# Linear attention in a larger kernel: elu as one maximum, inverses by logarithm and exponential, gate and residual folded into the output projection

## The chip, the core and the metric

The kernel runs on one core of one Trainium2 chip. The core has a matrix engine (PE), a vector engine (DVE), an activation engine (ACT), GpSimd (POOL) and a queue that issues transfers (SP). They run side by side, each through its own list of instructions in order, and wait for one another at semaphores. The time is the device time of one launch in microseconds (us). A median of several launches is compared.

## What is computed

The whole kernel is two layers: attention with wide heads, a token mix, differential attention and the mix again; then linear attention with an MLP, a mixture of experts, masked attention and the same experts. Only the linear attention (`_L1_attn_a_ref`) is touched by the change. There are 4 sequences of 512 tokens with 128 channels. `x` is the residual, and every convolution is over three neighbouring tokens of one channel:

```python
x = x + _dwconv(x, cpe1)
shortcut = x
xn = _ln(x, norm1)
act_res = silu(xn @ actp_w + actp_b)
xi = silu(_dwconv(xn @ in_w + in_b, dwc))
qk = xi @ qk_w + qk_b
q = elu(qk[..., :c]) + 1.0
k = elu(qk[..., c:]) + 1.0
z = 1.0 / (einsum('bhnd,bhmd->bhnm', qh, k_mean) + 1e-06)
kv = einsum('bhnd,bhne->bhde', k_rope, vh) * (1.0 / n)
attn = einsum('bhnd,bhde->bhne', q_rope, kv) * z
attn = attn + _dwconv(xi, lepe)
x = shortcut + attn * act_res @ out_w + out_b
x = x + _dwconv(x, cpe2)
return x + gelu(_ln(x, norm2) @ fc1_w + fc1_b) @ fc2_w + fc2_b
```

## The kernel before

Activations lie with the 128 channels on the partitions and the tokens along the free axis; `ch(t, c)` is piece c of buffer t, the 128x512 f32 values of sequence c (T = 512, B = 4, P = 128). PSUM has 8 banks of that size: `bankA[c]` are 0 to 3, `bankB[c]` 4 to 7. The functions `lin_pe`, `lin_act`, `lin_dve` and `lin_pool` hold the stage's program for each engine, written out by hand. Each is a row of loops over the four pieces, and nothing but these loops and the semaphores sets the order. `link` makes DVE wait for its own last result before it goes on. In order, the stage does this:

- layer norm 5 (`ln_pe`, `ln_act`, `ln_dve`), the first convolution (`conv_dve`: one operation at L304, one at L305, one at L306), layer norm 6;
- the projections to `XIL` and to the gate (L1536, L1537), ACT's `Identity` (L1613), ACT's four `Silu` of `GATE` (L1616), DVE's convolution, ACT's four `Silu` of `XI` (L1619);
- q and k (L1541, L1542). elu(t) + 1 is min(t, 0) on DVE (L1664), exponential on ACT (L1622, L1624), max(t, 0) on DVE (L1665), and the sum of both (L1670, L1671). L1672 sums k over the tokens and L1673 spreads the sum over a 128x128 block matrix `mats`;
- PE multiplies q with `mats` for the denominators (L1545) and turns k with the rotation (L1547); ACT fetches both (L1627, L1629). PE transposes `XI` (L1553), ACT fetches it (L1632), PE makes `kv` (L1559). DVE takes the reciprocals of the denominators (L1677), masks `kv` (L1680), PE rotates it (L1565), DVE copies it (L1684), PE makes the numerators (L1569);
- DVE multiplies by the reciprocal (L1689), adds the `lepe` convolution (L1691), multiplies by the gate (L1692); PE projects (L1572); DVE adds the bias and the residual `X1` (L1695) and convolves (L304 to L306);
- layer norm 7 (L244, square, L249, logarithm L266, exponential L272), and the MLP (L1581, L1639, L1587).

POOL computes the whole `lepe` convolution beside this (L1711 to L1718). ACT's functions come in tables; where the next function needs another one, an ACT_TABLE_LOAD stands before it in ACT's list.

## Time and profile before

| | |
|---|---|
| median of 3 runs | 1971.19 us (1965.56 to 1975.57) |
| the profiled execution | 1967.34 us |
| its span in the trace | 1965.4 us |
| DVE busy | 1259.5 us (64%) |
| PE busy | 1716.4 us (87%) |
| ACT busy | 1033.5 us (53%) |
| POOL busy | 753.7 us (38%) |

The span is what the trace shows of the execution, and nearly all of its time. Shares are averages over stages that have different limits; the stage of the change lies between about 990 and 1141 us of the trace and has to be read by itself. PEclk is the granted clock of PE as a share of 2.4 GHz, so 0.50 is the lower of its two levels, 1.2 GHz.

### The profile page before, as it was taken

To read this page: it belongs to the slowest core of one execution; us is meant where nothing else is said; L and a number is where in the kernel's file an instruction comes from. 1 tells how busy PE (TensorE), PEld (TensorE's weight loads), DVE (VectorE), ACT (ScalarE), POOL (GpSimd) and SP (SyncE) were. 2 spreads that over 40 slices of the span, in tenths; PEclk is the share of its full clock that TensorE was granted. 3 is DMA by queue.
4 is the path that set the end of the run, shared out by engine and by line. 5 is a ranking of instruction groups with operands and counts; after the bars stand their busy time and mean duration, and the time that the engine had idled before them with its cause. 6 is when DMAs were issued, how large, how long until landed. Compare 5 with 4: busy or idle time off the path is not lost.

```text
span 1965.4 us, 29603 instructions
## 1 busy us (share of the span) xinstructions
PE 1716.4 (87%) x10788; PEld 671.5 (34%) x10898; DVE 1259.5 (64%) x1628; ACT 1033.5 (53%) x1448; POOL 753.7 (38%) x885
## 2 busy tenths in 40 slices
PE   5999999998579899999666869999979997699998
PEld 2343444433222222222224334444422222344443
DVE  4677766772578898995459345555558981455554
ACT  5456655554557677777662433333437775332332
POOL 1577777777030111111005025555521110355554
PEclk9899999999879999999778879999978998799999
DMA  5011100101133321111000001101113110011101
GB/s 227 2 24 24 25 24 13 24 24 31 59 116 126 97 61 51 58 55 33 6 1 0 0 29 33 33 32 41 51 58 108 59 50 20 31 31 37 32 32 32
DMA packets 74506, 87.77 MB, mean 45 GB/s; under 512 B 27432, under 2 KB 50352, under 8 KB 74128
## 3 DMA queue, kind: packets, MB, share of 16 engines
q1 hardware_dynamic: 74384, 86.13, 14.2%
q8 instruction: 78, 1.28, 0.3%
q14 instruction: 44, 0.36, 0.1%
HBM read 64.34 MB, written 21.11 MB: 43 GB/s over the span
## 4 chain that ended last, share of the span: by engine, by line
PE 35%; issue 21%; POOL 16%; DVE 12%; ACT 6%; SPq 5%; DMA 4%; POOLq 1%; DVEq 0%; ACTq 0%
POOL arena L1972 13%; PE ps L449 4%; DVE mx_n L1275 3%; PE ps L1168 3%; PE ps L428 2%; DMA rsum_n<-sq 2%; PE ps L1152 2%; PE ps L1140 2%; PE ps L244 2%; PE ps L427 2%; PE ps L488 2%; PE ps L1183 2%; PE ps L487 1%; DVE mx L638 1%; POOL std L1345 1%
## 5 line engine op out<-in xcount | busy, mean ns | idle before, releaser
L1275 DVE TENSOR_REDUCE mx_n<-ps 128x2 f32<-128x1024 f32 x384 | 453.5, 1213 | 55.6 <-PE ps L1140 53.3
L1972 POOL TENSOR_TENSOR arena<-pbuf 128x512 bf16<-128x512 f32 x256 | 291.0, 1138 | 273.2 <-DVE pbuf L1916 273.1
L1858 ACT ACTIVATE pbuf<-ps 128x512 f32<-128x512 f32 x256 | 152.8, 597 | 379.4 <-PE ps L1783 369.5
L786 POOL TENSOR_TENSOR arena<-pbuf 128x512 bf16<-128x512 f32 x256 | 266.6, 1054 | 133.6 <-ACT pbuf L597 133.6
L1916 DVE TENSOR_TENSOR pbuf<-pbuf,ps 128x512 f32<-128x512 f32 x256 | 175.1, 684 | 211.6 <-PE ps L1783 168.7
L1262 ACT ACTIVATE pbuf<-ps 128x1024 f32<-128x1024 f32 x258 | 263.3, 1026 | 81.8 <-PE ps L1152 72.0
L1783 PE MATMUL ps<-arena,moe 128*128 128x512 bf16 (+1 forms) x753 | 286.7, 381 | 1.0
L597 ACT ACTIVATE pbuf<-ps 128x512 f32<-128x512 f32 x256 | 151.7, 596 | 181.9 <-PE ps L488 180.6
L638 DVE TENSOR_REDUCE mx<-ps 128x1 f32<-128x512 f32 x256 | 174.0, 686 | 112.8 <-PE ps L428 110.9
L1140 PE MATMUL ps<-arena 50*128 50x512 bf16 x768 | 155.0, 400 | 21.3 <-DVE mx_n L1275 9.6
L1168 PE MATMUL ps<-pbuf,arena 128*32 128x256 f32 x2064 | 168.0, 399 | 4.3 <-ACT sq L1236 4.1
L1152 PE MATMUL ps<-arena 58*128 58x512 bf16 x768 | 152.4, 394 | 15.7 <-DVE mx_n L1275 14.4
L1262 ACT ACTIVATE arena<-ps 128x1024 f32<-128x1024 f32 x126 | 128.7, 1026 | 41.9 <-PE ps L1152 37.1
L1373 POOL TENSOR_SCALAR shift_n<-mx_n 128x16 bf16<-128x16 f32 x48 | 12.8, 267 | 348.4 <-DVE mx_n L1275 348.4
L1781 PE MATMUL ps<-std,moe 128*128 128x512 bf16 x250 | 97.8, 391 | 15.7 <-DVE arena L1894 15.3
L1783 PEld LDWEIGHTS ps<-arena,moe 128*128 128x128 bf16 x768 | 75.2, 98 | 101.0 <-issue 3.0
L428 PE MATMUL ps<-arena 66*128 66x512 bf16 x256 | 100.1, 391 | 10.0 <-issue 5.4
L1781 PE MATMUL ps<-pbuf,moe 128*128 128x512 bf16 x254 | 98.8, 389 | 4.5 <-POOL arena L1972 4.3
L1782 PE MATMUL ps<-xn,moe 128*128 (+1 forms) x253 | 99.3, 392 | 1.1 <-issue 0.5
L1781 PE MATMUL ps<-xn,moe 128*128 (+1 forms) x246 | 96.1, 391 | 4.5 <-DVE pbuf L1916 4.2
L488 PE MATMUL ps<-arena 66*128 66x512 bf16 x256 | 97.5, 381 | 1.7 <-ACT pbuf L597 0.6
L1782 PE MATMUL ps<-std,moe 128*128 128x512 bf16 x251 | 98.0, 391 | 0.4
(248 smaller groups left out, 2661.2 us busy)
## 6 DMA issues: line engine op xcount, KB each, us to landing
arena<-e_w SPq DMA_DIRECT2D x64, 256.0 KB, 3.2
arena<-n_q SPq DMA_DIRECT2D x96, 96.0 KB
arena<-n_k SPq DMA_DIRECT2D x96, 96.0 KB
std<-a_rec SPq DMA_DIRECT2D x32, 256.0 KB, 3.9
moe<-moe_w SPq DMA_DIRECT2D x1, 6144.0 KB, 23.9
std<-n_rec SPq DMA_DIRECT2D x24, 256.0 KB
n_q<-arena SPq DMA_DIRECT2D x8, 384.0 KB, 3.1
n_k<-arena SPq DMA_DIRECT2D x8, 384.0 KB, 3.1
```

The lines of the kernel that those rows point to most:

```text
L638: nc.vector.reduce_max(mx[:, i * HH + h:i * HH + h + 1], score[n % 2], AX.X).then_inc(sem("a_max"), 1)
L786: nc.gpsimd.tensor_tensor(p_low[n % P_SLOTS], p_all[n % P_SLOTS], parts(p_all[n % P_SLOTS])[:, :, 1], ALU.subtract).then_inc(sem("a_rest"), 1)
L1140: last = nc.tensor.matmul(bank[:, j, :], qs[m][r, p, i * P:(i + 1) * P], ks[m][r, p, :], start=True, stop=True)
L1152: last = nc.tensor.matmul(bank[:, j, :], ks[m][r, p, i * P:(i + 1) * P], qs[m][r, p, :], start=True, stop=True)
L1168: last = nc.tensor.matmul(n_o[32 * h:32 * h + 32, q], vn[g % 4][:, i, h, :], self.weights(g, i)[:, h, q], start=(i == 0 and g % 2 == 0 and ...
L1262: nc.scalar.activation(self.weights(g, i)[:, 2 * p:2 * p + 2, :], self.slot("a", n), ACT.Exp, scale=D8 ** -0.5) \
L1275: nc.vector.reduce_max(mx_n[:, g % 2, at:at + 2], self.slot("d", n), AX.X).then_inc(self.s("max"), 1)
L1781: nc.tensor.matmul(bank, expert(kind, e, f, 1), hi, start=start, stop=False)
L1782: nc.tensor.matmul(bank, expert(kind, e, f, 0), hi, start=False, stop=False)
L1783: return nc.tensor.matmul(bank, expert(kind, e, f, 1), lo, start=False, stop=stop)
L1916: nc.vector.tensor_tensor(hid[n % 4], gate_sb[n % 4], u_bank[n % 2], ALU.mult) \
L1972: nc.gpsimd.tensor_tensor(hid_rest[n % 4], hid[n % 4], parts(hid[n % 4])[:, :, 1], ALU.subtract) \
```

## The change

Seven edits are made, all in the four functions of the stage.

1. elu(t) + 1 is now max(t + 1, exp(min(t, 0))): one `scalar_tensor_tensor` reads the PSUM bank and the exponential. For q, the negative part is now made by ACT (`Relu` of -t, then `Exp` with scale -1); DVE makes it for k only. All of k is projected into bankA ahead of all of q into bankB.
2. The four `Silu` of `XI` come ahead of those of `GATE`.
3. The denominators are fetched by `Ln` and inverted by `Exp` with scale -1, both on ACT. The reciprocal on DVE is gone.
4. The gate is multiplied into the inverse (DVE) and into `lepe` (POOL). PE then projects `lepe` x gate and the gated numerators into the same bank, one after the other.
5. The residual `X1` is added by PE too, as a product with the identity into that bank; ACT adds `out_b` as it fetches the bank.
6. POOL makes pieces 0 and 1 of `lepe`; DVE makes pieces 2 and 3, with `conv_dve`.
7. Five tiny operations on constants stand before layer norm 5 on DVE, where two stood behind it.

The core of the diff (the lines left out are removals named above, and the numbering of `l_tap`):

```diff
@@ -1534,42 +1534,62 @@
...
-                nc.tensor.matmul(bankA[c], w("m_qk", 0, P), ch(XI, c), start=True, stop=True).then_inc(sem("l_q"), 1)
-                nc.tensor.matmul(bankB[c], w("m_qk", P, P), ch(XI, c), start=True, stop=True).then_inc(sem("l_k"), 1)
+            for c in range(B):
+                pe.wait_ge(sem("l_silu"), c + 1)
+                nc.tensor.matmul(bankA[c], w("m_qk", P, P), ch(XI, c), start=True, stop=True).then_inc(sem("l_qk"), 1)
+            for c in range(B):
+                pe.wait_ge(sem("l_silu"), B + c + 1)
+                nc.tensor.matmul(bankB[c], w("m_qk", 0, P), ch(XI, c), start=True, stop=True).then_inc(sem("l_qk"), 1)
...
+            den(0)
+            den(1)
+            kv(0)
+            den(2)
+            kv(1)
+            den(3)
+            kv(2)
+            kv(3)
             for c in range(B):
                 pe.wait_ge(sem("l_kvset"), c + 1)
                 nc.tensor.matmul(bankB[c][:, 0:P], k("rope"), sub(kvs, c), start=True, stop=True) \
                     .then_inc(sem("l_rkv"), 1)
+
+            for c in range(B):
+                pe.wait_ge(sem("l_dn"), c + 1)
+                nc.tensor.matmul(bankA[c], k("ident"), ch(X1, c), start=True, stop=False)
             for c in range(B):
                 pe.wait_ge(sem("l_rkvset"), c + 1)
                 nc.tensor.matmul(bankB[c], sub(rkv, c), ch(QF, c), start=True, stop=True).then_inc(sem("l_num"), 1)
             for c in range(B):
+                pe.wait_ge(sem("l_lg"), c + 1)
+                nc.tensor.matmul(bankA[c], w("m_out"), ch(XN, c), start=False, stop=False)
                 pe.wait_ge(sem("l_gated"), c + 1)
-                nc.tensor.matmul(bankA[c], w("m_out"), ch(EQ, c), start=True, stop=True).then_inc(sem("l_out"), 1)
+                nc.tensor.matmul(bankA[c], w("m_out"), ch(EQ, c), start=False, stop=True).then_inc(sem("l_out"), 1)
...
+                act.wait_ge(sem("l_qk"), B + c + 1)
+                act.wait_ge(sem("l_signs"), 1)
+                nc.scalar.activation(ch(EQ, c), bankB[c], ACT.Relu, bias=less_q, scale=-1.0).then_inc(sem("l_relu"), 1)
+                act.wait_ge(sem("l_relu"), c + 1)
+                nc.scalar.activation(ch(EQ, c), ch(EQ, c), ACT.Exp, scale=-1.0).then_inc(sem("l_exp"), 1)
+                act.wait_ge(sem("l_kt"), c + 1)
+                nc.scalar.activation(ch(KT, c), bankA[c], ACT.Copy).then_inc(sem("l_tokens"), 1)
...
-                nc.scalar.activation(ch(XIL, c), bankA[c], ACT.Identity, bias=v("tiny")).then_inc(sem("l_dn"), 1)
...
+                nc.scalar.activation(ch(XIL, c), bankA[c], ACT.Ln, bias=v("tiny")).then_inc(sem("l_dn"), 1)
+            for c in range(B):
+                act.wait_ge(sem("l_dn"), c + 1)
+                nc.scalar.activation(ch(XIL, c), ch(XIL, c), ACT.Exp, scale=-1.0).then_inc(sem("l_inv"), 1)
+            for c in range(B):
+                act.wait_ge(sem("l_out"), c + 1)
+                nc.scalar.activation(ch(EK, c), bankA[c], ACT.Identity, bias=v("out_b")).then_inc(sem("l_xo"), 1)
...
+                link(dve, nc.vector.scalar_tensor_tensor(ch(KF, c), bankA[c], more_k, ch(EK, c), ALU.add, ALU.max))
...
-                nc.vector.reciprocal(ch(XIL, c), ch(XIL, c)).then_inc(sem("l_inv"), 1)
+                dve.wait_ge(sem("l_exp"), B + c + 1)
+                nc.vector.scalar_tensor_tensor(ch(QF, c), bankB[c], more_q, ch(EQ, c), ALU.add, ALU.max) \
+                    .then_inc(sem("l_qf"), 1)
+            conv_dve(dve, XN, XI, 2, "lepe_w1", "lepe_w0", "lepe_w2", "lepe_b").then_inc(sem("l_lepe"), 1)
...
+            conv_dve(dve, XN, XI, 3, "lepe_w1", "lepe_w0", "lepe_w2", "lepe_b").then_inc(sem("l_lepe"), 1)
...
+                nc.vector.tensor_tensor(ch(XIL, c), ch(XIL, c), ch(GATE, c), ALU.mult).then_inc(sem("l_ig"), 1)
...
-                nc.vector.tensor_tensor(ch(EQ, c), ch(EQ, c), ch(GATE, c), ALU.mult).then_inc(sem("l_gated"), 1)
-            for c in range(B):
-                dve.wait_ge(sem("l_out"), c + 1)
-                link(dve, nc.vector.scalar_tensor_tensor(ch(EK, c), bankA[c], v("out_b"), ch(X1, c), ALU.add, ALU.add))
+                nc.vector.tensor_tensor(ch(EQ, c), bankB[c], ch(XIL, c), ALU.mult).then_inc(sem("l_gated"), 1)
+            for c in range(B):
+                dve.wait_ge(sem("l_xo"), c + 1)
...
+                pool.wait_ge(sem("l_silu"), B + c + 1)
+                nc.gpsimd.tensor_tensor(ch(XN, c), ch(XN, c), ch(GATE, c), ALU.mult).then_inc(sem("l_lg"), 1)
```

How this changes each engine's list is seen at three places. `arena`, `u_buf`, `pbuf` and `parts_out` are the buffers' homes in SBUF, `ps` is PSUM, and L numbers behind the change are those of the changed kernel.

ACT before, from the gate to the transposed tokens (the pairs L1627 and L1629 come three times more):

```order
L1616 ACT_TABLE_LOAD
L1616 ACTIVATE arena<-ps,vsb 128x512 x4
L1619 ACTIVATE arena<-arena 128x512 x4
L1622 ACT_TABLE_LOAD
L1622 ACTIVATE u_buf<-u_buf 128x512
L1624 ACTIVATE u_buf<-u_buf 128x512
...
L1627 ACTIVATE arena<-ps,vsb 128x512
L1629 ACTIVATE parts_out<-ps 128x512
...
L1632 ACTIVATE pbuf<-ps 128x512 x4
```

ACT in the changed kernel, the same stretch and on to the output (L1647, L1649 and L1651 come three times more):

```order
L1636 ACT_TABLE_LOAD
L1636 ACTIVATE arena<-arena 128x512 x4
L1639 ACTIVATE arena<-ps,vsb 128x512 x4
L1642 ACT_TABLE_LOAD
L1642 ACTIVATE u_buf<-u_buf 128x512 x4
L1647 ACTIVATE u_buf<-ps,small 128x512
L1649 ACTIVATE u_buf<-u_buf 128x512
L1651 ACTIVATE parts_out<-ps 128x512
...
L1654 ACTIVATE pbuf<-ps 128x512 x4
L1658 ACT_TABLE_LOAD
L1658 ACTIVATE arena<-ps,vsb 128x512 x4
L1661 ACT_TABLE_LOAD
L1661 ACTIVATE arena<-arena 128x512 x4
L1664 ACTIVATE u_buf<-ps,vsb 128x512 x4
```

The `Silu` of `XI` (L1636) has moved ahead of the gate's (L1639). Two loads have been added, for the `Ln` and the `Exp` of the inverses, and none before `Relu` (L1647).

DVE in the changed kernel, from the last piece's k to the gated numerators:

```order
L1704 SCALAR_TENSOR_TENSOR pbuf<-ps,small,u_buf 128x512
L1705 TENSOR_REDUCE small<-pbuf 128x1
L1706 TENSOR_SCALAR sq<-ksb,small 128x128
L1710 SCALAR_TENSOR_TENSOR arena<-ps,small,u_buf 128x512 x4
L304 TENSOR_SCALAR arena<-arena,vsb 128x512
...
L1715 SCALAR_TENSOR_TENSOR sq<-ps,ksb 128x128 x4
L304 TENSOR_SCALAR arena<-arena,vsb 128x512
...
L1720 COPY std<-ps 128x128 x4
L1723 TENSOR_TENSOR arena<-arena 128x512 x4
L1727 TENSOR_TENSOR u_buf<-ps,arena 128x512 x4
```

Where `L1677 RECIPROCAL` stood four times, there is now one `lepe` convolution (L304 to L306) ahead of the masking of `kv` (L1715) and one behind it, ahead of the copies (L1720).

PE in the changed kernel, from `kv` of the last piece to the output projections:

```order
L1564 MATMUL ps<-pbuf,parts_out 128x128 x8
L1579 MATMUL ps<-sq,ksb 128x128 x4
L1584 MATMUL ps<-arena,ksb 128x512 x4
L1587 MATMUL ps<-arena,std 128x512 x4
L1590 MATMUL ps<-arena,wsb 128x512
L1592 MATMUL ps<-u_buf,wsb 128x512
```

Four products with the identity (L1584) now stand between the rotation of `kv` and the numerators (L1587), and each piece's projection (L1592) has a second one ahead of it (L1590).

## Rows read from the trace of the kernel before

**Rows 1.** The page: span, and shares of the chain that ended last.

```profile
span 1965.4 us, 29603 instructions
PE 35%; issue 21%; POOL 16%; DVE 12%; ACT 6%; SPq 5%; DMA 4%; POOLq 1%; DVEq 0%; ACTq 0%
```

**Rows 2.** Stretches: length, busy of PE, PEld, DVE, ACT, POOL, PEclk, DMA.

```profile
990.00:1141.00 151.00, 107.63 (x259) 48.45 (x257) 88.60 (x126) 67.09 (x100) 28.37 (x20) 0.81 0.00 0
1028.00:1033.00 5.00, 5.00 (x7) 2.12 (x8) 2.77 (x4) 3.81 (x6) 4.82 (x4) 0.54 0.00 0
...
1079.00:1090.00 11.00, 7.39 (x8) 2.14 (x9) 9.09 (x14) 1.79 (x3) 0.00 (x0) 0.56 0.00 0
1104.00:1130.00 26.00, 26.00 (x62) 11.54 (x61) 2.89 (x4) 10.61 (x16) 0.00 (x0) 0.99 0.00 0
```

**Rows 3.** The chain that ended last, in the stage: start, us, what.

```profile
996.70 0.16 DVE vsb L1652
...
1051.89 12.89 DVE arena L1677 x4
...
1105.52 0.86 PE ps L1581 x2
```

**Rows 4.** Timeline of ACT: start, us, what, idle before it and its releaser.

```profile
1022.82 0.69 ACT L1613 ACTIVATE arena<-ps,vsb 128x512 f32<-128x512 f32 x1 [1.03 <-PE ps L1536]
...
1024.82 2.42 ACT L1616 ACTIVATE arena<-ps,vsb 128x512 f32<-128x512 f32 x4
1027.12 2.20 ACT L1619 ACTIVATE arena<-arena 128x512 f32<-128x512 f32 x4
1029.33 1.28 ACT L1622 ACT_TABLE_LOAD   x1
1030.71 0.63 ACT L1622 ACTIVATE u_buf<-u_buf 128x512 f32<-128x512 f32 x1
...
1054.49 2.06 ACT L1632 ACTIVATE pbuf<-ps 128x512 f32<-128x512 f32 x4
1081.82 0.60 ACT L262 ACTIVATE sq<-ps 128x512 f32<-128x512 f32 x1 [25.27 <-PE ps L244]
...
1097.85 2.19 ACT L272 ACTIVATE sq<-sq 128x512 f32<-128x512 f32 x4
```

**Rows 5.** Timeline of PE.

```profile
1027.82 2.08 PE L1541 MATMUL ps<-arena,wsb 128*128 128x512 f32 x2 [4.17 <-ACT arena L1619]
...
1053.79 1.91 PE L1553 MATMUL ps<-ksb,arena 128*128 128x128 f32 x16
1055.54 3.74 PE L1559 MATMUL ps<-pbuf,parts_out 128*128 128x128 f32 x32
...
1088.50 2.07 PE L244 MATMUL ps<-arena,ksb 128*128 128x512 f32 x2 [0.74 <-DVE arena L306]
1090.36 5.45 PE L249 MATMUL ps<-sq,ksb 128*128 128x512 f32 x8
```

**Rows 6.** Timeline of DVE.

```profile
1035.06 0.74 DVE L1665 TENSOR_SCALAR pbuf<-ps,vsb 128x512 f32<-128x512 f32 x1
...
1042.30 0.69 DVE L1672 TENSOR_REDUCE small<-pbuf 128x1 f32<-128x512 f32 x1
...
1045.27 1.24 DVE L1673 TENSOR_SCALAR sq<-ksb,small 128x128 f32<-128x128 f32 x1
...
1065.82 1.57 DVE L1684 COPY std<-ps 128x128 f32<-128x128 f32 x4 [0.30 <-PE ps L1565]
1068.87 0.69 DVE L1689 TENSOR_TENSOR u_buf<-ps,arena 128x512 f32<-128x512 f32 x1 [1.48 <-PE ps L1569]
...
1077.10 0.74 DVE L1695 SCALAR_TENSOR_TENSOR u_buf<-ps,vsb,arena 128x512 f32<-128x512 f32 x1
...
1079.91 0.75 DVE L1695 SCALAR_TENSOR_TENSOR u_buf<-ps,vsb,arena 128x512 f32<-128x512 f32 x1
```

**Rows 7.** Timeline of POOL.

```profile
1045.16 1.26 POOL L1714 TENSOR_TENSOR arena<-arena,xn 128x511 f32<-128x511 f32 x1
```

More of the change, by code:

```diff
@@ L1611, in lin_act @@
             for c in range(B):
-                act.wait_ge(sem("l_in"), c + 1)
+                act.wait_ge(sem("l_in"), 2 * c + 1)
                 nc.scalar.activation(ch(XIL, c), bankA[c], ACT.Identity, bias=v("in_b")).then_inc(sem("l_xil"), 1)
             for c in range(B):
-                act.wait_ge(sem("l_actp"), c + 1)
-                nc.scalar.activation(ch(GATE, c), bankB[c], ACT.Silu, bias=v("actp_b")).then_inc(sem("l_gate"), 1)
+                act.wait_ge(sem("l_conv"), c + 1)
@@ L1617, in lin_act @@
+                nc.scalar.activation(ch(XI, c), ch(XI, c), ACT.Silu).then_inc(sem("l_silu"), 1)
             for c in range(B):
-                act.wait_ge(sem("l_conv"), c + 1)
-                nc.scalar.activation(ch(XI, c), ch(XI, c), ACT.Silu).then_inc(sem("l_xi"), 1)
+                act.wait_ge(sem("l_in"), 2 * c + 2)
+                nc.scalar.activation(ch(GATE, c), bankB[c], ACT.Silu, bias=v("actp_b")).then_inc(sem("l_silu"), 1)
             for c in range(B):
-                act.wait_ge(sem("l_neg"), 2 * c + 1)
@@ L1661, in lin_dve @@
             for c in range(B):
-                for bank, low, high, bias, ready in ((bankA[c], EQ, QF, "q_b", "l_q"), (bankB[c], EK, KF, "k_b", "l_k")):
-                    dve.wait_ge(sem(ready), c + 1)
-                    nc.vector.tensor_scalar(ch(low, c), bank, v(bias), 0.0, ALU.add, ALU.min).then_inc(sem("l_neg"), 1)
-                    nc.vector.tensor_scalar(ch(high, c), bank, v(bias), 0.0, ALU.add, ALU.max) \
-                        .then_inc(sem("l_pos"), 1)
+                dve.wait_ge(sem("l_qk"), c + 1)
+                nc.vector.tensor_scalar(ch(EK, c), bankA[c], v("k_b"), 0.0, ALU.add, ALU.min).then_inc(sem("l_neg"), 1)
             for c in range(B):
-                dve.wait_ge(sem("l_pos"), 2 * c + 2)
-                dve.wait_ge(sem("l_exp"), 2 * c + 2)
-                nc.vector.tensor_tensor(ch(QF, c), ch(QF, c), ch(EQ, c), ALU.add)
-                link(dve, nc.vector.tensor_tensor(ch(KF, c), ch(KF, c), ch(EK, c), ALU.add))
+                dve.wait_ge(sem("l_exp"), c + 1)
+                link(dve, nc.vector.scalar_tensor_tensor(ch(KF, c), bankA[c], more_k, ch(EK, c), ALU.add, ALU.max))
                 link(dve, nc.vector.reduce_sum(small[:, 30 + c:31 + c], ch(KF, c), AX.X))
@@ L1705, in lin_pool @@
         def lin_pool(pool):
-            for c in range(B):
-                pool.wait_ge(sem("l_xi"), c + 1)
-                pool.wait_ge(sem("l_actp"), c + 1)
+            for c in range(2):
+                pool.wait_ge(sem("l_silu"), c + 1)
+                pool.wait_ge(sem("l_in"), 2 * c + 2)
                 d, s, t = ch(XN, c), ch(XI, c), ch(xn, c)
```

49 lines of the change are left out of this document (27 added, 22 removed).

## Prediction

> **What bounds the kernel now.** The page comes first: it gives the span and says that the chain that ended last runs over all engines, with DVE at 12% of it [rows 1]. PE is 87% busy over the whole, so shares say little about one stage. Next the stretches. In the stage of the change, 151 us long, no engine fills its time: PE is busy for 107.63, DVE for 88.60, ACT for 67.09, and DMA for nothing [rows 2]. A stage like that is a ladder of hand-overs, and a saved microsecond counts only if it stands on the ladder. So the chain itself comes next. It runs through DVE for nearly the whole middle of the stage. Its largest piece by far is the four reciprocals, 12.89 us, while PE and ACT have nothing [rows 3]. The timelines give the rungs [rows 4 to 6]: PE's first q product starts at 1027.82, the reciprocals at 1051.8 (with 12.98 us of their own, of which the chain has 12.89), the four masks of `kv` at 1064.7, L1689 at 1068.87, L1695 at 1077.10, and the last centring product of layer norm 7 at 1088.50. From the first to the last of these are 60.7 us. I lay out the changed stage on the same rungs, counting from that first product (call it zero).
>
> **Ahead of zero.** The constants now stand where DVE waits for ACT in layer norm 5. The two behind it stood on the chain, 0.16 us each with their hops [rows 3]: 0.3 us gained. `Silu` of `XI` came behind four of the gate, and 1027.12 - 1024.82 = 2.3 us lie between the two starts [rows 4]. The convolutions end at 1026.3, so only the fourth `Silu` could still wait, and PE's first product needs only the first: 2.3 us gained. Together 2.6.
>
> **Zero to the last q.** Before, 24.0 us (1051.8 - 1027.82): sixteen DVE operations at 0.74 us, 0.66 from start to start, then four rounds of two sums, one reduction of 0.69 and the block [rows 6]. After: the products come with a low clock at first, as now (the first takes 2.08 [rows 5], PEclk is 0.54 over 1028 to 1033 [rows 2]), the fourth ends at about 6.1. DVE's fourth minimum ends at 6.8. ACT has the four `Silu` of `XI` and of the gate (4.6), a load of 1.28 and the first exponential of 0.63 [rows 4] behind it by 5.9, so DVE starts k's first maximum at 6.8. A round is 0.75 (priced as L1695, the same kind of operation on a bank), 0.72 and 0.2, so 1.7, and the fourth ends at 13.6. For q, ACT goes through `Relu` (0.60, as the `Square` on a bank), `Exp` (0.63) and the copy of the turned k (0.60) for each piece [rows 4]. The first copy needs the first block and four turns of 1.05 to 1.9, and ends near 10.4. With 1.85 a round, q's fourth exponential ends at 15.4 and DVE's last maximum at 16.2. The three others are hidden in ACT's rounds. 16.2 against 24.0: 7.8 gained.
>
> **To the masks.** Before, 12.9: PE's work on `kv` is hidden behind the reciprocals. After, nothing hides it: the last piece's transposes (a quarter of 1.91), four denominator products of 0.86 [rows 3] and 32 `kv` records in 3.74 [rows 5] run end to end, 7.7, plus a hop: `kv` is whole at 24.1. 7.9 against 12.9: 5.0 gained. Beside it, ACT does `Ln` and `Exp`. The fourth denominator leaves PE at 22.0; `Ln` 0.69, a load of 1.28 and four `Exp` in 2.19 [rows 4] end at 26.3, and the first inverse is there at 24.7. DVE reaches the first one at 27.9, so both loads cost nothing as long as PE and DVE are no faster than this; without the cover they would cost 2.6. DVE's `lepe` piece 2 (2.03, the 2.81 between two L1695 less the first of the four operations [rows 6]) falls into its wait for `kv`.
>
> **To the first gated numerator.** Before, 4.2 (1068.87 - 1064.7). After: the last mask 0.2, `lepe` piece 3 2.03, four copies 1.57 [rows 6], four products of inverse and gate at 0.6 (as L1689, 0.69 with overlap): 6.2, so 30.3. PE's identity products (4 x 0.86) end at 28.9, the first numerator at 29.9, just in time. 2.0 lost. POOL's product with the gate is done before it for pieces 0 to 2, and piece 3 long before PE wants it.
>
> **To the first piece out.** Before, 8.2 (1077.10 - 1068.87), three operations a piece. After, numerators come every 0.86, so DVE is done at 33.2, but PE can start the two projections only behind the fourth numerator; the first bank is whole at 34.2, ACT's `Identity` takes 0.69 [rows 4], DVE convolves from 35.0. 4.7 against 8.2: 3.5 gained.
>
> **To layer norm 7.** Before, 11.4 (1088.50 - 1077.10), four times 2.81. After, four times 2.03 and a hop, 8.3: 3.1 gained. Behind that nothing changes in kind.
>
> **The sum.** 2.6 + 7.8 + 5.0 - 2.0 + 3.5 + 3.1 = 20.0. Two prices are not in it. First, DVE and POOL get in each other's way. L1673 took 1.24 us, and its end (1046.51) is that of POOL's L1714 (1046.42) [rows 6, 7]; on a 128x128 operation that otherwise takes some 0.3 this is 0.9 of waiting. In the changed kernel POOL works on its two pieces and the first two gate products until about zero + 16, beside all four of DVE's k rounds. Bounds: none, or four such waits (3.8); I take 1.0, since two of them were in the old ladder too. Second, the clock. The old ladder hid the low clock of `kv` behind the reciprocals; the new one doesn't. If PE is low in that stretch for 3 us, it costs 1.5; if it stays high in layer norm 7, where it was 0.56 [rows 2] and its last centring took 2.07 and four L249 5.45 [rows 5], it gives 2.7 back at most (1.05 for the one, 1.6 for the waits of `Ln` behind the others). I take 1.0 lost. So the gain is **18 us**. Against the profiled execution itself that is 1967.3 - 18 = 1949.3; the median of the runs shown is 3.9 above it, so for a median I forecast 1971.2 - 18 = **1953 us**.
>
> The Trainium skill, in "SBUF — State Buffer", section "Who interferes with whom", says that VectorE and GpSimd lock a port pair for a whole instruction, and that VectorE takes it with two SBUF inputs or in a two-port mode (`tensor_scalar` among them), but not for a reduction. That fits L1673's wait. By this rule only the block operation of each k round is open to it (the maximum reads a bank), where the row alone would put all three operations of a round at risk. With half of the open ones hit by 0.9, the sum would be 20.0 - 1.0 - 1.8 = 17.2 by the rule and 20.0 - 1.0 - 5.4 = 13.6 by the row.
>
> **Rivals.** *ACT is the bound* (9%). Edits 1, 3 and 5 give ACT 4 `Relu`, 8 operations for the inverses instead of 4, and the last addition. For it: q's exponentials already end behind k's rounds (15.4 against 13.6), and each piece's copy of k sits between two of them. Against it: ACT idles for 25.27 us at one stretch now [rows 4]. If each of the four rounds loses another 1.3 to the queue, and both added loads and one more `Identity` come onto the ladder (2.6 + 0.7), the gain is 18 - 5.2 - 3.3 = 9.5, so 1962: under what a measurement of this kernel tells from no change, which is about 0.5%, or 9.9 us. The Trainium skill, in "ScalarE: Activation LUTs", section "Rules for kernel authors", wants `relu`, `max` and `add` on VectorE; no row before has ACT and DVE doing the same operation on the same bank, though `Identity` with a bias (0.69) is no slower than L1695 (0.74).
>
> *The clock stays high* (6%): PE has fewer gaps, and neither the first products (1.8 less until DVE can start; 0.9 of it counts) nor `kv` nor layer norm 7 meet the low clock: 20 - 1 + 0.9 + 2.7 = 22.6, so 1948.6.
>
> *Slower* (4%): the low clock holds. The new ladder leans on PE four products more in a row. If PE stays at 1.2 GHz from zero to the end of the MLP, the products on the ladder double (7.2 for denominators and `kv`, 5.8 where two projections a piece take 3.4 and outrun the 2.03 of a convolution, some 5 elsewhere), which eats the 18. Then the 26 us of the MLP, now at 0.99 [rows 2], take 26 more: 1971 + 26 = 1997. It decides once more than some 10 us of the MLP run low. Against it: before, the clock was at 0.99 for the MLP although it was at 0.56 just ahead of layer norm 7 [rows 2].
>
> *The change hardly shows* (7%): DVE and POOL collide four times and ACT's rounds slip by 1 us, so 18 - 2.8 - 4 = 11, and the runs' own spread (1965.6 to 1975.6) swallows part of it.
>
> The forecast has the rest, 74%, with a gain of 13 to 22 and a time of 1949 to 1958. **Range:** up to ACT's case, down to the high clock and 4 us more for the spread of medians: 1944 to 1963. Faster by over 0.5%: the forecast, the high clock and a third to a half of the two weak cases, 0.85; within 0.5%: 0.11; slower: 0.04.
>
> **What would show it.** The first q or k product about 2.6 us earlier against layer norm 5; the distance from there to the last L244 of layer norm 7 about 45 us instead of 60.7; no idle DVE of more than 4 us in it except ahead of the first k maximum and the first mask; both added table loads ending before DVE wants the inverse; `kv`'s last record some 8 us after q's last maximum; and from layer norm 7 on, the same distances as before. The prediction is wrong if any stage outside this one changes its length by more than a few microseconds, if DVE waits for an inverse, or if the first convolution of the output starts later than zero + 38.

## Result

The changed kernel is faster: 1945.49 us median of 4 runs (1943.88 to 1952.02) against 1970.93 (4 runs, 1965.56 to 1975.57). The ratio is 0.9885, with a 95% interval of 0.9858 to 0.9911, so 17.5 to 28 us of 1970.9. Forecast were 1953 in a range of 1944 to 1963, a gain of 18, with 74% on 1949 to 1958. So the median lies in the range and below the part of it that had most of the weight.

The span, from the page of the changed kernel:

```profile
span 1942.1 us, 29731 instructions
```

The span went down by 23.3 us (1965.4 to 1942.1). To see where, I marked both traces at four instructions of PE: the first product of the stage's input projection (L1536, "P"), the first q or k product (the prediction's zero, "Z"), the last centring product of layer norm 7 (L244, "C") and the first fc1 product ("F"). Each distance is the difference of two starts in PE's timeline.

```
            P to Z   Z to C   C to F   P to F
before       13.72    60.68    11.41    85.81
changed      10.45    43.36     8.86    62.67
```

23.1 us of the 23.3 lie between P and F. Ahead of P the changed run is 2.4 us later (1016.50 against 1014.10) and behind F 2.5 us shorter, in code that the change leaves alone, but for the constants. These do what they should: from DVE's first scaling of layer norm 5 to its first convolution are 2.40 us (996.98 to 999.38), where they were 2.77 (994.12 to 996.89).

The rungs in PE's timeline after the change, from the first k product to layer norm 7 ([rows 5] are those of before; each f32 product of the program stands as two records):

```profile
1026.95 3.70 PE L1540 MATMUL ps<-arena,wsb 128*128 128x512 f32 x8 [1.86 <-ACT arena L1636]
1030.49 3.60 PE L1543 MATMUL ps<-arena,wsb 128*128 128x512 f32 x8
...
1044.64 1.88 PE L1559 MATMUL ps<-arena,sq 128*128 128x512 f32 x4
...
1052.54 3.60 PE L1584 MATMUL ps<-arena,ksb 128*128 128x512 f32 x8
1055.98 3.60 PE L1587 MATMUL ps<-arena,std 128*128 128x512 f32 x8
1059.41 1.02 PE L1590 MATMUL ps<-arena,wsb 128*128 128x512 f32 x2
...
1070.31 1.12 PE L244 MATMUL ps<-arena,ksb 128*128 128x512 f32 x2 [0.90 <-DVE arena L306]
1071.27 3.60 PE L249 MATMUL ps<-sq,ksb 128*128 128x512 f32 x8
```

Two things are to be seen. From 1044.64 to 1066 PE has no gap: where it used to wait behind the reciprocals it now sets when the first output is ready. From there on it is DVE's four convolutions (1062.05 to 1070.26) that the last centring waits for. And PE is fast almost everywhere: four k products (eight records) in 3.70 us, where the first q product alone took 2.08, and the four L249 in 3.60 instead of 5.45 [rows 5]. The stretches say the same (columns as in [rows 2]):

```profile
990.00:1118.00 128.00, 102.66 (x282) 47.42 (x280) 65.93 (x106) 75.92 (x113) 17.62 (x14) 0.93 0.00 1
...
1044.00:1060.00 16.00, 16.00 (x72) 9.87 (x71) 10.98 (x23) 8.78 (x13) 2.53 (x2) 1.00 0.00 1
1084.00:1110.00 26.00, 26.00 (x61) 11.40 (x60) 2.89 (x4) 10.59 (x16) 0.00 (x0) 0.99 0.00 1
```

PE is busy for all of the 16 us from 1044 on, and PEclk of the stage is 0.93 instead of 0.81. The Trainium skill ("TensorE: Matmul & The Clock Gate", Part 1) says that activity lifts PE's clock from 1.2 to 2.4 GHz; these rows agree, 0.81 with PE busy for 107.63 of 151 us before and 0.93 with 102.66 of 128 now.

DVE's timeline, from k's minima to the first convolution of the output:

```profile
1028.34 3.10 DVE L1700 TENSOR_SCALAR u_buf<-ps,vsb 128x512 f32<-128x512 f32 x4
1033.36 0.75 DVE L1704 SCALAR_TENSOR_TENSOR pbuf<-ps,small,u_buf 128x512 f32<-128x512 f32 x1 [1.92 <-ACT u_buf L1642]
...
1036.57 0.83 DVE L1706 TENSOR_SCALAR sq<-ksb,small 128x128 f32<-128x128 f32 x1
...
1040.53 0.94 DVE L1706 TENSOR_SCALAR sq<-ksb,small 128x128 f32<-128x128 f32 x1
1041.38 2.71 DVE L1710 SCALAR_TENSOR_TENSOR arena<-ps,small,u_buf 128x512 f32<-128x512 f32 x4
...
1047.45 0.29 DVE L1715 SCALAR_TENSOR_TENSOR sq<-ps,ksb 128x128 f32<-128x128 f32 x1 [1.33 <-PE ps L1564]
...
1057.79 2.59 DVE L1727 TENSOR_TENSOR u_buf<-ps,arena 128x512 f32<-128x512 f32 x4
1062.05 0.55 DVE L304 TENSOR_SCALAR arena<-u_buf,vsb 128x512 f32<-128x512 f32 x1 [1.68 <-ACT u_buf L1664]
```

DVE waits for ACT ahead of the first maximum of k (1.92 us), for PE ahead of each mask, and for ACT's copy of the first output.

### The profile page after: what moved, and what is told of

It reads as the page before. It is cut to its first block, busy times and chain, and to the rows that moved or that the text cites. A ratio compares the mean times of both kernels' runs of the same rounds, so it can differ in the third digit from the quotient of the medians.

```text
span 1942.1 us, 29731 instructions
## 1 busy us (share of the span) xinstructions
PE 1720.9 (89%) x10914; PEld 669.1 (34%) x10914; DVE 1237.4 (64%) x1613; ACT 1041.7 (54%) x1462; POOL 742.0 (38%) x879
## 3 DMA queue, kind: packets, MB, share of 16 engines
q8 instruction: 78, 1.28, 0.3%
## 4 chain that ended last, share of the span: by engine, by line
PE 38%; issue 20%; POOL 17%; DVE 10%; ACT 5%; SPq 4%; DMA 4%; POOLq 1%; DVEq 0%; ACTq 0%
POOL arena L2013 13%; PE ps L449 5%; DVE mx_n L1275 4%; PE ps L1168 3%; PE ps L427 3%; DMA rsum_n<-sq 2%; PE ps L428 2%; PE ps L1152 2%; PE ps L1140 2%; PE ps L487 2%; PE ps L488 2%; PE ps L244 2%; PE ps L1183 2%; PE ps L455 1%; POOL std L1345 1%
## 5 line engine op out<-in xcount | busy, mean ns | idle before, releaser
L1824 PE MATMUL ps<-arena,moe 128*128 128x512 bf16 (+1 forms) x768 | 292.3, 381 | 0.0
L1822 PE MATMUL ps<-std,moe 128*128 128x512 bf16 x256 | 100.2, 391 | 15.4 <-DVE arena L1935 15.4
L427 PE MATMUL ps<-arena 128*128 128x512 bf16 x256 | 101.0, 394 | 10.3 <-DVE mx L638 8.6
L1822 PE MATMUL ps<-xn,moe 128*128 (+1 forms) x256 | 100.4, 392 | 4.2 <-DVE pbuf L1957 4.2
L428 PE MATMUL ps<-arena 66*128 66x512 bf16 x256 | 100.8, 394 | 0.0
L1823 PE MATMUL ps<-xn,moe 128*128 (+1 forms) x256 | 100.4, 392 | 0.0
L1823 PE MATMUL ps<-std,moe 128*128 128x512 bf16 x256 | 100.0, 391 | 0.0
```

The costliest lines, as they stand in the source:

```text
L1822: nc.tensor.matmul(bank, expert(kind, e, f, 1), hi, start=start, stop=False)
L1823: nc.tensor.matmul(bank, expert(kind, e, f, 0), hi, start=False, stop=False)
L1824: return nc.tensor.matmul(bank, expert(kind, e, f, 1), lo, start=False, stop=stop)
```

## Experiments

Three theories are set against each other. The *ladder*: a saving counts down to the next engine's work, rung by rung, as in the prediction. The *reciprocals*: their 12.9 us are the gain. The *clock*: the stage is faster because PE has fewer gaps and runs at 2.4 GHz. The same four marks were read from every trace:

```
               P to Z   Z to C   C to F   P to F
before          13.72    60.68    11.41    85.81
b_elu           14.25    56.86    10.19    81.30
b_inv           14.33    54.35    11.47    80.15
b_warm          13.75    57.21     8.86    79.82
a_recip         11.46    54.18     8.86    74.50
a_order         13.78    44.45     8.86    67.09
a_resid_dve     11.46    45.04    10.18    66.68
a_conv_early    11.69    43.79     8.87    64.35
a_again         11.65    43.77     8.86    64.28
changed         10.45    43.36     8.86    62.67
a_pool_late     10.50    43.23     8.87    62.60
a_gate_conv      9.95    41.23     8.86    60.04
a_best           9.95    40.28     8.87    59.10
```

Labels with b_ start from the kernel before, those with a_ from the changed one. Outside P to F all thirteen traces run the same code but for a few tiny operations, and yet P comes between 1012.8 and 1019.8 us and the part behind F takes between 862.3 and 870.2. So the distances in the stage carry these experiments; the time of a single whole run can't show a difference of a few microseconds.

### b_inv: the inverses alone

```diff
-                nc.scalar.activation(ch(XIL, c), bankA[c], ACT.Identity, bias=v("tiny")).then_inc(sem("l_dn"), 1)
+                nc.scalar.activation(ch(XIL, c), bankA[c], ACT.Ln, bias=v("tiny")).then_inc(sem("l_dn"), 1)
...
+            for c in range(B):
+                act.wait_ge(sem("l_dn"), c + 1)
+                nc.scalar.activation(ch(XIL, c), ch(XIL, c), ACT.Exp, scale=-1.0).then_inc(sem("l_inv"), 1)
...
-                nc.vector.reciprocal(ch(XIL, c), ch(XIL, c)).then_inc(sem("l_inv"), 1)
```

> The kernel before with one edit: the denominators are inverted by Ln and Exp on ACT, and DVE's reciprocals go. Ladder theory (a saving counts only down to the next engine's work): kv leaves PE at 1059.3 in the old trace, so the masks start there and not at 1064.7; first q product to the last centring of layer norm 7 shrinks from 60.7 to about 55.3, to 53 if PE's clock then stays high. The whole is 5 to 8 us faster. Reciprocal theory (their 12.9 us are the gain): 47.8, whole 13 us faster. Clock theory: little unless the clock rises.

1958.91 us against 1967.28, ratio 0.9956 (0.9942 to 0.9969). Z to C is 54.35, 6.3 shorter, and DVE's first masks show why it isn't 12.9:

```profile
1058.47 0.29 DVE L1680 SCALAR_TENSOR_TENSOR sq<-ps,ksb 128x128 f32<-128x128 f32 x1 [4.75 <-PE ps L1559]
1059.37 0.29 DVE L1680 SCALAR_TENSOR_TENSOR sq<-ps,ksb 128x128 f32<-128x128 f32 x1 [0.60 <-PE ps L1559]
```

With the reciprocals gone, DVE waits for `kv`, 4.75 us and then 0.60 a piece. The reciprocal theory is out. But the ladder's part is less than 6.3. PE's rotation and numerators, in b_inv:

```profile
1060.95 1.06 PE L1565 MATMUL ps<-sq,ksb 128*128 128x128 f32 x8
1061.84 3.60 PE L1569 MATMUL ps<-arena,std 128*128 128x512 f32 x8
```

and in the kernel before:

```profile
1064.98 2.08 PE L1565 MATMUL ps<-sq,ksb 128*128 128x128 f32 x8 [5.70 <-DVE sq L1680]
1066.85 5.26 PE L1569 MATMUL ps<-arena,std 128*128 128x512 f32 x8
```

The rotation starts 4.5 us earlier against Z (32.7 behind it instead of 37.2). The other 1.9 us come between the rotation and DVE's first multiplication (2.03 instead of 3.89 us), where PE, without the wait of 5.70 us ahead of it, has the high clock. The expected 53 for a high clock was missed because `kv` itself ended 1.4 us later than in the kernel before (k's rounds took 12.0 us instead of 10.8, with longer block operations).

### a_recip: the changed kernel with the reciprocals back

```diff
-                nc.scalar.activation(ch(XIL, c), bankA[c], ACT.Ln, bias=v("tiny")).then_inc(sem("l_dn"), 1)
-            for c in range(B):
-                act.wait_ge(sem("l_dn"), c + 1)
-                nc.scalar.activation(ch(XIL, c), ch(XIL, c), ACT.Exp, scale=-1.0).then_inc(sem("l_inv"), 1)
+                nc.scalar.activation(ch(XIL, c), bankA[c], ACT.Identity, bias=v("tiny")).then_inc(sem("l_dn"), 1)
...
+            for c in range(B):
+                dve.wait_ge(sem("l_dn"), c + 1)
+                nc.vector.reciprocal(ch(XIL, c), ch(XIL, c)).then_inc(sem("l_inv"), 1)
```

> The changed kernel with the reciprocals back on DVE, ahead of the masks. Ladder theory: DVE starts them at about zero + 20 and ends at zero + 33, where the masks now end at zero + 25: the distance from the first k product to the last centring grows from 43.4 to about 51.5, and by up to 3 more if the clock falls while PE waits. Whole: 8 to 12 us slower than the changed kernel. Reciprocal theory: 13 us and more.

1958.38 us, ratio 0.9955 to the kernel before (0.993 to 0.9979). Z to C is 10.8 longer than in the changed kernel's first trace and 10.4 longer than in a_again (below), which is the fairer one, since its k products took the same 5.40 us:

```profile
1059.10 2.07 PE L1579 MATMUL ps<-sq,ksb 128*128 128x128 f32 x8 [7.80 <-DVE sq L1715]
1060.97 5.09 PE L1584 MATMUL ps<-arena,ksb 128*128 128x512 f32 x8
```

PE waits 7.80 us for the mask, and then the rotation takes 2.07 instead of 1.06 and the four identity products 5.09 instead of 3.60: 2.5 us for the low clock on top of the 7.9 of the ladder. On the ladder the same reciprocals took 4.5 us in b_inv. There they run beside PE's work up to the end of `kv` for 7.5 us (1051.80 to 1059.28 in the trace of before), here for 5.4 (1045.91 to 1051.31): the other edits have taken away part of what hid them.

### b_warm: only the clock

Products that nobody reads fill PE's gaps of the kernel before, three ahead of the q products, six ahead of the denominators, five ahead of the rotation, and one between each two centrings of layer norm 7; the first of them:

```diff
+            pe.wait_ge(sem("l_xil"), 1)
+            for _ in range(3):
+                nc.tensor.matmul(bankA[0], k("ident"), ch(x, 0), start=True, stop=True)
             for c in range(B):
                 pe.wait_ge(sem("l_xi"), c + 1)
```

> The kernel before with products whose results nobody reads in PE's gaps of the stage (3, 6, 5 and three single ones), so that the clock can stay high. Clock theory (most of the 24 us of the stage is the clock): over 12 us faster. Ladder theory: the low clock costs only where PE stands on the ladder: about 1 us at the first q product, 2 us at the rotation of kv and the numerators, 2.5 us in layer norm 7; whole 4 to 6 us faster, 60.7 becomes about 57.8, and last centring to first fc1 product 11.4 becomes about 8.9.

1962.70 us, ratio 0.9964 (0.9942 to 0.9986). P to F is 6.0 shorter: 3.5 on Z to C, 2.55 on C to F. So in the kernel before, the clock alone is worth about a quarter of the 23.1; by whole runs the interval is 2.8 to 11.4 us, so less than half. Of the 3.5, 1.7 come ahead of the reciprocals and 1.8 between the rotation and the first numerator. The largest single part is layer norm 7, where the last centring and the four L249 stand on the chain:

```profile
1089.91 1.12 PE L244 MATMUL ps<-arena,ksb 128*128 128x512 f32 x2 [0.83 <-DVE arena L306]
1090.87 3.60 PE L249 MATMUL ps<-sq,ksb 128*128 128x512 f32 x8
```

### b_elu: the elu edit alone

```diff
-                    nc.vector.tensor_scalar(ch(high, c), bank, v(bias), 0.0, ALU.add, ALU.max) \
-                        .then_inc(sem("l_pos"), 1)
...
-                nc.vector.tensor_tensor(ch(QF, c), ch(QF, c), ch(EQ, c), ALU.add)
-                link(dve, nc.vector.tensor_tensor(ch(KF, c), ch(KF, c), ch(EK, c), ALU.add))
+                nc.vector.scalar_tensor_tensor(ch(QF, c), bankA[c], more_q, ch(EQ, c), ALU.add, ALU.max)
+                link(dve, nc.vector.scalar_tensor_tensor(ch(KF, c), bankB[c], more_k, ch(EK, c), ALU.add, ALU.max))
```

> The kernel before with the elu edit alone (max(t + 1, exp(min(t, 0))) read from the bank, for q and k, both minima still on DVE). Eight operations of 0.66 go, 5.3 us if DVE alone set the pace. Ladder theory: the eight products end 9.6 us after the first at the clock of before, the last minimum is ready at zero + 10.2 instead of zero + 13.2, and the maxima take 0.75 where the sums took 0.60: 2 to 3 us faster in the stage, 60.7 becomes 57.7 to 58.7.

One run, 1962.41 us. Z to C is 56.86: 3.8 gained, more than the 2 to 3 expected and less than 5.3. The first maximum follows the last minimum at zero + 10.5, near the expected 10.2, instead of zero + 13.2. That gives 2.7. The other 1.1 are the four rounds, 9.7 us instead of 10.8: they take 2.36 to 2.54 each, without the two long waits of the kernel before (1.24 at L1673 [rows 6], 1.58 at an L1671). A maximum reads a bank, where the sum had two SBUF tiles, which would explain it; this one run doesn't show that by itself, but see the last section for the maxima of the other traces.

### a_order: the Silu order undone

```diff
             for c in range(B):
-                act.wait_ge(sem("l_conv"), c + 1)
-                nc.scalar.activation(ch(XI, c), ch(XI, c), ACT.Silu).then_inc(sem("l_silu"), 1)
-            for c in range(B):
                 act.wait_ge(sem("l_in"), 2 * c + 2)
-                nc.scalar.activation(ch(GATE, c), bankB[c], ACT.Silu, bias=v("actp_b")).then_inc(sem("l_silu"), 1)
+                nc.scalar.activation(ch(GATE, c), bankB[c], ACT.Silu, bias=v("actp_b")).then_inc(sem("l_gate"), 1)
+            for c in range(B):
+                act.wait_ge(sem("l_conv"), c + 1)
+                nc.scalar.activation(ch(XI, c), ch(XI, c), ACT.Silu).then_inc(sem("l_silu"), 1)
```

> The changed kernel with the four Silu of the gate again ahead of those of XI. By the prediction's term: 2.3 us later from layer norm 6 to the last centring of layer norm 7. Ladder theory after seeing the trace: ACT's list up to the first exponential has the same work in either order and the first maximum of k waits for that exponential, so only what the later k products add is lost: 0.5 to 1.5 us; the first k product comes 2.3 later, and the distance from it to the last centring shrinks by 1 to 2 us.

One run: 1949.32 us. P to C is 58.23, against 55.42 in a_again and 53.81 in the changed kernel. a_again is the fairer one, since the clock rose equally late in its input projection. 2.8 us, then: more than my new expectation (0.5 to 1.5), and more than the prediction's 2.3. All of it is there at k's first maximum: 2.1 by the first product, which is the prediction's term, and 0.7 by products that are slower than in a_again (6.11 us instead of 5.40). What I had missed is in two rows, the first from PE's timeline:

```profile
1030.05 6.11 PE L1540 MATMUL ps<-arena,wsb 128*128 128x512 f32 x8 [4.17 <-ACT arena L1639]
```

and, in ACT's timeline,

```profile
1034.66 0.63 ACT L1642 ACTIVATE u_buf<-u_buf 128x512 f32<-128x512 f32 x1 [1.08 <-DVE u_buf L1700]
```

PE's products come late and take 6.11 us, so ACT, though it is at its exponentials as early as before, waits for DVE's minima, and DVE for PE. ACT's list is the limit only as long as PE is ahead of it.

### a_again: the changed kernel once more

> The changed kernel itself once more, beside the others on one chip. Ladder theory: first k product to the last centring of layer norm 7 is 43.4 again, within 1 us whatever the clock does at the first k products; last centring to the first fc1 product 8.9. Clock theory: if the stage's gain came from a lucky phase of the clock, these distances differ by several us.

1951.27 us, 6 runs (1945.01 to 1954.86), against 1970.79: ratio 0.9901 (0.9872 to 0.993). Z to C is 43.77 and C to F 8.86. And this run did meet the low clock at the first k products:

```profile
1030.09 5.40 PE L1540 MATMUL ps<-arena,wsb 128*128 128x512 f32 x8 [1.86 <-ACT arena L1636]
...
1069.82 3.13 PE L244 MATMUL ps<-arena,ksb 128*128 128x512 f32 x6
```

5.40 instead of 3.70 for the same four, and Z to C is only 0.4 longer. In the first trace DVE waited for ACT's exponential anyway, so its first maximum starts at zero + 6.1 here and at zero + 6.4 there. Behind it two things nearly cancel: k's rounds take 7.46 us instead of 8.02, with shorter waits at the block operation, and PE, at the low clock again, needs 1.3 us more from the last turn of k through the transposes (L1553 takes 3.13 us instead of 2.29). P to Z differs by 1.2 (the clock rose 1.5 products later in the projection). So the luck in the first half of the stage is about 1.6 us between two executions of one kernel; layer norm 7 is fast in both. The profiled execution of the result was the lucky kind: of the six traces whose k products follow a gap of 1.86 us, two have 3.70 and four have 5.40.

### a_conv_early: lepe piece 3 ahead of the masks

```diff
             conv_dve(dve, XN, XI, 2, "lepe_w1", "lepe_w0", "lepe_w2", "lepe_b").then_inc(sem("l_lepe"), 1)
+            conv_dve(dve, XN, XI, 3, "lepe_w1", "lepe_w0", "lepe_w2", "lepe_b").then_inc(sem("l_lepe"), 1)
...
-            conv_dve(dve, XN, XI, 3, "lepe_w1", "lepe_w0", "lepe_w2", "lepe_b").then_inc(sem("l_lepe"), 1)
```

> The changed kernel with lepe piece 3 ahead of the masks on DVE. The prediction's term (piece 3 stands on the ladder between the masks and the copies) says 2.0 us faster. The trace says that PE works without a gap from the first denominator product to the output projections, so moving DVE's work there gives 0: first k product to last centring stays at 43.4.

One run, 1949.26 us. Z to C is 43.79, against 43.77 in a_again with the same clock at the k products: nothing. DVE now has its products of inverse and gate done early and waits for PE's numerators:

```profile
1057.92 2.49 DVE L1723 TENSOR_TENSOR arena<-arena 128x512 f32<-128x512 f32 x4
1062.08 0.69 DVE L1727 TENSOR_TENSOR u_buf<-ps,arena 128x512 f32<-128x512 f32 x1 [1.67 <-PE ps L1587]
```

### a_pool_late: POOL out of the way of k's rounds

```diff
             for c in range(2):
+                pool.wait_ge(sem("l_km"), B)
                 pool.wait_ge(sem("l_silu"), c + 1)
```

> The changed kernel with POOL waiting for the fourth block of k before it starts lepe. Lock theory (the block operation waits for a POOL instruction in progress): L1706 takes 0.29 four times instead of 0.43, 0.83, 0.29, 0.94, and the four rounds of k take 6.8 us instead of 7.5 to 8.0. POOL then meets DVE's products of inverse and gate instead, which have 1.8 us to spare before PE wants them. First k product to the last centring: 42.8 to 44.5. Rival: the block operations stay as long, because something else delays them.

One run, 1947.30 us. Without POOL beside it, L1706 takes 0.29 all four times, and the rounds 6.82 (1029.34 to 1036.16) instead of 8.02. The price turns up later: when POOL's products with the gate run, DVE's four products of inverse and gate take 5.80 us instead of 2.98.

```profile
1035.96 0.29 DVE L1706 TENSOR_SCALAR sq<-ksb,small 128x128 f32<-128x128 f32 x1
...
1049.89 5.80 DVE L1723 TENSOR_TENSOR arena<-arena 128x512 f32<-128x512 f32 x4
```

POOL's own four ran beside them:

```profile
1050.09 6.73 POOL L1760 TENSOR_TENSOR arena<-arena 128x512 f32<-128x512 f32 x4
```

So the waits are due to POOL. Z to C is 43.23 against 43.36, but that doesn't mean that the waits were free, as two rows of PE's timeline show:

```profile
1039.43 1.88 PE L1559 MATMUL ps<-arena,sq 128*128 128x512 f32 x4
...
1056.35 1.13 PE L1592 MATMUL ps<-u_buf,wsb 128*128 128x512 f32 x2 [1.13 <-DVE u_buf L1727]
```

PE starts the denominators at zero + 16.2 instead of zero + 17.7, and its numerators are 1.5 us earlier too: 1.2 by the rounds and 0.3 by the first maximum. Then it has to wait 1.13 us for DVE's gated numerators, which the slower products of inverse and gate have made late. The run moves the collision from one place of the ladder to another. What the stage would take without both, no run shows.

### a_resid_dve: the residual back on DVE

```diff
-                pe.wait_ge(sem("l_dn"), c + 1)
-                nc.tensor.matmul(bankA[c], k("ident"), ch(X1, c), start=True, stop=False)
...
-                nc.scalar.activation(ch(EK, c), bankA[c], ACT.Identity, bias=v("out_b")).then_inc(sem("l_xo"), 1)
...
-                dve.wait_ge(sem("l_xo"), c + 1)
+                dve.wait_ge(sem("l_out"), c + 1)
+                link(dve, nc.vector.scalar_tensor_tensor(ch(EK, c), bankA[c], v("out_b"), ch(X1, c), ALU.add, ALU.add))
```

> The changed kernel with edit 5 undone: PE makes no products with the identity, and DVE adds bias and residual from the bank (0.75) instead of ACT. Ladder theory: PE's 3.4 us go, but DVE, which ends its gated numerators 3 us later than PE could then use them, has 2.81 instead of 2.03 a piece: first k product to the last centring grows from 43.4 or 43.8 to about 45. With fewer products PE may meet layer norm 7 at the low clock again (8.9 to the first fc1 product becomes up to 11.4). If PE's extra products were what the output waits for: 3 us shorter.

One run, 1949.52 us. Z to C is 45.04, 1.3 longer than in a_again (whose k products had the same 5.40), and C to F 10.18. The last centring has the low clock again:

```profile
1072.86 2.07 PE L244 MATMUL ps<-arena,ksb 128*128 128x512 f32 x2 [1.69 <-DVE arena L306]
```

Four products more for PE buy 1.3 us on DVE, and 1.3 more by the clock in layer norm 7, as far as one run shows it.

### a_gate_conv: the early gate

ACT's `Silu` of the gate goes right behind each copy, in its waits; lepe piece 3 is moved as in a_conv_early.

```diff
             for c in range(B):
                 act.wait_ge(sem("l_in"), 2 * c + 1)
                 nc.scalar.activation(ch(XIL, c), bankA[c], ACT.Identity, bias=v("in_b")).then_inc(sem("l_xil"), 1)
+                act.wait_ge(sem("l_in"), 2 * c + 2)
+                nc.scalar.activation(ch(GATE, c), bankB[c], ACT.Silu, bias=v("actp_b")).then_inc(sem("l_gate"), 1)
...
-            for c in range(B):
-                act.wait_ge(sem("l_in"), 2 * c + 2)
-                nc.scalar.activation(ch(GATE, c), bankB[c], ACT.Silu, bias=v("actp_b")).then_inc(sem("l_silu"), 1)
```

> The changed kernel with two moves: ACT makes each Silu of the gate right behind that piece's copy, in waits it has there anyway (it idled 1.53, 1.03 and 1.03 us between the copies), and DVE makes lepe piece 3 ahead of the masks instead of behind them. Ladder theory: in the trace of the changed kernel the first maximum of k waits 1.92 us for ACT's exponential, and ACT now comes to it 2.4 us sooner, so 1.9 us faster than the changed kernel from the first output of layer norm 6 to layer norm 7, and nothing for the convolution. If ACT's list were not what k waits for: no change.

1941.40 us (6 runs, 1937.30 to 1948.05), ratio 0.9862 to the kernel before (0.9832 to 0.9892), with a_again at 0.9901 beside it. P to F is 60.04, 2.6 less than in the changed kernel, 2.1 of it on Z to C: 1.7 at k's first maximum, and 0.4 because the rounds behind it met POOL less (7.59 us instead of 8.02). DVE goes from the minima to the maximum with no wait:

```profile
1028.04 2.72 DVE L1699 TENSOR_SCALAR u_buf<-ps,vsb 128x512 f32<-128x512 f32 x4
1030.76 0.75 DVE L1703 SCALAR_TENSOR_TENSOR pbuf<-ps,small,u_buf 128x512 f32<-128x512 f32 x1
```

### a_best: the identity products behind the numerators

```diff
-            for c in range(B):
-                pe.wait_ge(sem("l_dn"), c + 1)
-                nc.tensor.matmul(bankA[c], k("ident"), ch(X1, c), start=True, stop=False)
...
+                pe.wait_ge(sem("l_dn"), c + 1)
+                nc.tensor.matmul(bankA[c], k("ident"), ch(X1, c), start=True, stop=False)
                 pe.wait_ge(sem("l_lg"), c + 1)
```

> The kernel with the early gate and the early lepe piece, and PE's identity product of a piece now right ahead of its two projections instead of all four ahead of the numerators. Ladder theory: in a_gate_conv DVE waits 1.67 us for the first numerator; with the products behind them the first output comes sooner, but PE still ends its sixteen products at the same time, so the last convolution starts 1.1 us sooner: first k product to last centring 40.1 instead of 41.2. If DVE set the pace there, nothing.

Z to C is 40.28, 0.95 less than in a_gate_conv, as expected (40.1). Now even the convolutions wait for PE's output:

```profile
1054.44 0.55 DVE L304 TENSOR_SCALAR arena<-u_buf,vsb 128x512 f32<-128x512 f32 x1 [1.64 <-ACT u_buf L1662]
1057.02 0.55 DVE L304 TENSOR_SCALAR arena<-u_buf,vsb 128x512 f32<-128x512 f32 x1 [0.46 <-ACT u_buf L1662]
```

1944.96 us (4 runs, 1938.47 to 1948.08), ratio 0.9886 (0.986 to 0.9912): one microsecond is not to be told from the spread of whole runs, and by these neither from the changed kernel. By the stage's own distances it is the fastest, 59.10 from P to F; by whole runs a_gate_conv has the lowest median, and their intervals overlap.

## Why the prediction was right, point by point

The direction and the range held, and the ladder is the mechanism. The size was missed: the gain is 25 us where 18 were forecast, and 1945.49 lies outside the 1949 to 1958 that had 74%. a_again, with 1951.27 and a gain of 19.5, lies inside. What the trace of the result looks like is the rival *The clock stays high*, which had 6%: its 22.6 is close to the 23.1 of the stage. That execution was lucky by some 1.6 us against a_again, so a part of the miss is luck too.

The rungs came within a microsecond. Counted from zero, forecast and trace: k's first maximum 6.8 and 6.4; q's last one over at 16.2 and 17.1; the last mask starting at 24.1 and 24.9; the first gated numerator at 30.3 and 30.8; the first convolution of the output at 35.0 and 35.1; the last centring at 43.3 and 43.36. The sum of the six terms, 20.0, became 20.6 between P and C, and 21.0 with the constants ahead of P; POOL's waits are in that. Another 2.55 came behind C, where nothing was to change. At several rungs, though, the time was right and the engine that set it was not the one that I had named.

- **Ahead of zero**: 2.6 forecast; measured 3.27 on P to Z and 0.37 for the constants, of which about 1.2 is the clock in the input projection (a_again has 2.07 on P to Z). a_order gives the order of the `Silu` 2.8 in the stage, 2.1 of it up to the first product.
- **Zero to the last q**: 7.8 forecast, 6.8 measured (1041.38 + 2.71 is zero + 17.1). The difference is POOL at the block operations, 1.2 us, less 0.4 by the earlier first maximum. That maximum was not set by slow products and DVE's minima, as forecast, but by ACT. And q's last maximum is not on the ladder at all: PE needs it only for its fourth denominator product, at 1049.01. b_elu gives the elu edit alone 3.8.
- **To the masks**: 5.0 forecast, 5.1 measured, but by another path. I had the last piece's transposes (0.5 us) start behind q's last maximum. In the trace PE goes from the fourth block operation (over at 1041.47) through the last turn of k and the transposes of all four pieces (16 records, 2.29 us) to the denominators and `kv` without a gap. Two errors nearly cancel here: this path starts 1.7 us ahead of zero + 16.2, and the turn and the transposes take 2.7 us more than the 0.5. That only the part of the reciprocals beyond PE's `kv` counts is what b_inv and a_recip show: 4.5 and 7.9 us on the ladder instead of 12.9. Both added loads cost nothing: the first inverse is there at 1052.7, DVE wants it at 1054.88.
- **To the first gated numerator**: 2.0 lost in the sum, 1.8 in the trace, but the step named the wrong cause. I put `lepe` piece 3 on the ladder; a_conv_early takes it off and gains nothing, since PE's rotation, identity products and numerators end at the same time.
- **To the first piece out** and **to layer norm 7**: 3.5 and 3.1 forecast, 4.0 and 3.1 measured; a_resid_dve shows the residual's part, 1.3 of the net.
- **The deduction for POOL** (1.0) was about right: the block operations cost k's rounds 1.2, and these are on the ladder, as the denominators of a_pool_late show, which start 1.5 earlier.
- **ACT as the bound**: ACT does set k's first maximum (1.92 us of DVE's wait), and a_gate_conv gains 1.7 by that. Behind it PE has no gap from the last turn of k to the projections, so ACT holds up nothing there; only its copy of the first output (0.69) stands on the ladder, as forecast.
- **Slower by a low clock to the end of the MLP**: PEclk is 0.99 there, as before.
- **The signs**: DVE waits for no inverse, the first convolution of the output starts at zero + 35.1 and not behind 38, and `kv`'s last record ends 7.7 us behind q's last maximum. The sign "from layer norm 7 on, the same distances as before" did not hold: C to F is 2.55 shorter.

**The deduction for the clock** (1.0) had the wrong sign. This is the step that failed. I read [rows 5] as if `kv` had run at the low clock behind the reciprocals. It hadn't: its 32 records in 3.74 us are the pace of the changed kernel (16 in 1.95), and the stretch has PEclk 1.00:

```profile
1052.00:1059.40 7.40, 7.28 (x60) 6.61 (x58) 7.40 (x3) 3.84 (x8) 5.03 (x5) 1.00 0.01 2
```

What ran at the low clock before was the work behind PE's gaps: the first q product (2.08 us), the rotation (2.08 behind 5.70 us of waiting), and layer norm 7 (2.07 for the last centring). The work that fills the ladder keeps PE busy there. C to F fell by 2.55, and b_warm gives the kernel before just that 2.55 by filling gaps alone; a_resid_dve loses 1.3 of it with PE's four products. With the 1.2 ahead of zero that is some 3.7 us gained in this trace where 1.0 was to be lost. The prediction had layer norm 7 rightly priced at 2.7 at most, but set a larger loss against it. Some of that loss does show in a_again, 1.3 us up to the transposes, and none in the trace of the result.

What stays open is the rest of whole runs: the changed kernel's medians were 25 us and 20 us under the kernel before on two occasions (0.9885 and 0.9901), while the stage gives 23.1 and 21.5. The parts ahead of P and behind F differ by some 2.5 us either way between these two traces, and by up to 7 and 8 us among all thirteen, in code that is nearly the same. The cause is not known. The mean granted clock doesn't show it: from F to the end it is 0.94 in both traces.

## What to carry to other kernels

When a stage is a chain of hand-overs, lay the new program out rung by rung from measured durations, engine by engine, and take the later of two at each rung; six terms gave every rung within a microsecond here, partly because errors cancelled, while naming which engine sets a rung needed the new trace and experiments. An operation taken off the chain is worth what lies between it and the next engine's work: the same reciprocals of 12.9 us were worth 4.5 us on the ladder of one version and 7.9 on the other's, with some 2 us more by the clock in each. A run that moves a collision elsewhere, as a_pool_late does, shows what it cost only if the rungs between are read too; the total hides it. Work moved onto PE in its idle time may cost less than nothing, because it also keeps its clock up for what follows.
